# A feed-forward layer moved into the first preparation, and a second preparation without regrouped copies

### What is the reference?

```python
xn = _layernorm(x)
s = _L0_attn_ref(xn, gamma, w_qkv, w_out)          # l2-normalised rows, 8 heads of 128, causal
g = _silu(_L0_ffn_ref(xn, w_up, w_down))
x = x + s * g
xn = _layernorm(x)
s = _L1_attn_ref(xn, ...)                          # 16 heads of 8, two relative terms, Wo, layer norm
g = _silu(_L1_ffn_ref(xn, ...))                    # 16 experts, two per token, and a shared one
x = x + s * g

def _ternary_linear(x, w):                         # _L0_ffn_ref: up, exact GELU, down
    alpha = jnp.mean(jnp.abs(w))
    w_t = jnp.sign(w) * (jnp.abs(w) > 0.5 * alpha)
    rms = jnp.sqrt(jnp.sum(x * x, -1)) / jnp.sqrt(d)
    return (x / (rms + EPS)) @ w_t.T
```

### What was edited?

The feed-forward layer runs inside the first preparation, which goes in chunks of 512 tokens rather than 1024. The second normalisation's statistics are taken from the first's variance. The sum of squares is the diagonal of a product of the hidden values with themselves (high by high, high by low, low by high), cut out with the identity. The ternary weights are made on GpSimd. The silu is stored in S, and the first attention multiplies its result into it and adds it to X, batch by batch. The second preparation stores no regrouped copies and no normalised rows; the second attention loads each 128 tokens of the stacks four times (once for each place within four) and multiplies by a mask as wide as the tokens; the projection makes the normalised rows again on GpSimd. The cut diff:

```diff
@@ l0_prepare
+                def scaled(c):
+                    if c >= 2:
+                        dve.wait_ge(tp_ok, 2 * (c - 1))
+                    for i in range(KT):
+                        k = c * KT + i
+                        nc.vector.tensor_scalar(Z[:, c % 2, i, 1:DIM], X[:, k, 1:DIM], mv[:, k, 0:1], za[:, k:k + 1],
+                                                ALU.subtract, ALU.mult)
+                        u = nc.vector.tensor_scalar(U[:, c % 2, i], X[:, k, :], mv[:, k, 0:1], ub[:, k:k + 1],
+                                                    ALU.subtract, ALU.mult)
+                    u.then_inc(zu_ok, 1)
...
+                def keep(c):
+                    t = slice(c * KT, (c + 1) * KT)
+                    dve.wait_ge(dn_ok, c + 1)
+                    nc.vector.tensor_copy(S[:, t, :], DP[:, :].rearrange("p (t c) -> p t c", t=KT)).then_inc(y_ok, 1)
+                    step(nc.vector.tensor_tensor(diag[:, :, :], GR[:, :].rearrange("p (t c) -> p t c", t=KT),
+                                                 bc_mid(ident[:, :], KT), ALU.mult))
+                    nc.vector.tensor_reduce(ss[:, t], diag[:, :, :], AX.X, ALU.add).then_inc(y_ok, 1)
...
+                for c in range(1, NCK + 2):
+                    if c + 1 < NCK:
+                        scaled(c + 1)
+                    if 2 <= c < NCK:
+                        lows(c)
+                    if c <= 3:
+                        gammas(c - 1)
+                    if WP_AT <= c < WP_AT + 4:
+                        weights_low(c - WP_AT)
+                    if c >= 2:
+                        keep(c - 2)
+                dve.wait_ge(y_ok, 2 * NCK)
+                nc.vector.tensor_scalar(ss[:, :], ss[:, :], 1.0 / FF, None, ALU.mult).then_inc(rms_in, 1)
+                dve.wait_ge(rms_ok, 1)
...
+                for c in range(CH):
+                    t = slice(c * CT, (c + 1) * CT)
+                    nc.vector.tensor_tensor(S[:, t, :], S[:, t, :], bc_last(rr[:, t], P), ALU.mult).then_inc(pre_ok, 1)
...
+                def up(c):
+                    pe.wait_ge(tp_lo, 2 * c + 2)
+                    for f in range(FT):
+                        n = c * FT + f
+                        if n >= 3:
+                            pe.wait_ge(gelu_ok, n - 2)
+                        w = tu[:, f * P:(f + 1) * P]
+                        nc.tensor.matmul(UP[n % 3][:, :], w, UH[:, c % NU], start=True, stop=False)
+                        nc.tensor.matmul(UP[n % 3][:, :], w, UL[:, c % NU], start=False, stop=True).then_inc(up_ok, 1)
+                def down(c):
+                    pe.wait_ge(hl_ok, (c + 1) * FT)
+                    if c >= 1:
+                        pe.wait_ge(y_ok, 2 * c)
+                    for k in range(KT):
+                        o = slice(k * P, (k + 1) * P)
+                        for f in range(FT):
+                            hh, hl = Hh[:, c % 2, f, o], Hl[:, c % 2, f, o]
+                            first, last = f == 0, f == FT - 1
+                            nc.tensor.matmul(DP[:, o], hh, td[:, f, :], start=first, stop=False)
+                            nc.tensor.matmul(GR[:, o], hh, hh, start=first, stop=False)
+                            nc.tensor.matmul(GR[:, o], hh, hl, start=False, stop=False)
+                            nc.tensor.matmul(DP[:, o], hl, td[:, f, :], start=False, stop=last)
+                            mm = nc.tensor.matmul(GR[:, o], hl, hh, start=False, stop=last)
+                    mm.then_inc(dn_ok, 1)
...
+                for c in range(1, NCK + 2):
+                    if c < NCK:
+                        turned(c)
...
+                    if c <= NCK:
+                        up(c - 1)
+                    if c >= 2:
+                        down(c - 2)
@@ l0_attention
-                    nc.gpsimd.tensor_copy(S[:, bass.ds(b * LT, LT), :], Sb[:, :, :]).then_inc(s_kept, 1)
+                    t = bass.ds(b * LT, LT)
+                    nc.gpsimd.tensor_tensor(S[:, t, :], S[:, t, :], Sb[:, :, :], ALU.mult).then_inc(s_kept, 1)
+                    pool.wait_ge(s_kept, b + 1)
+                    nc.gpsimd.tensor_tensor(X[:, t, :], X[:, t, :], S[:, t, :], ALU.add)
@@ l0_ffn
-                        nc.vector.tensor_tensor(H2[:, c % 2, f, :], Hb[:, c % 2, f, :], Hb[:, c % 2, f, :],
-                                                ALU.mult).then_inc(sq_ok, 1)
...
-                        nc.vector.tensor_tensor(H2[:, c % 2, x, :], H2[:, c % 2, x, :], H2[:, c % 2, y, :],
-                                                ALU.add).then_inc(sq_ok, 1)
...
@@ l1_prepare
                         halves(d[:, :, :, c * 512:(c + 1) * 512], hs[:, n % 4], order, qk_out[n % 4])
-                        sp.wait_ge(hx_hi, n + 1)
-                        sp.wait_ge(hx_ok, n + 1)
-                        halves(dx[:, :, :, c, :], hx[:, n % 4], order, c, hx_out[n % 4])
-                    if c == NCK - 2:
-                        sp.wait_ge(xn_ok, CH)
-                        sp.dma_start(xn_d.rearrange("(t p) n -> p t n", p=P), XN[:, :, :]).then_inc(xn_out, 16)
...
-                        nc.vector.tensor_copy(*grouped(n % 4, 0)).then_inc(hx_hi, 1)
@@ l1_attention
-            return (dst.rearrange("p h (a j) -> p h a j", j=JG),
-                    src.unsqueeze(3).to_broadcast([P, H1, n, JG]),
-                    gm[:, :].unsqueeze(1).unsqueeze(1).to_broadcast([P, H1, n, JG]))
+            return dst, src, bc_mid(gmk[:, :], H1)
...
-                    wait_for(sp, kd_ok, b * LT)
+                def key_rows(b, q):
+                    wait_for(sp, kd_ok, b * LT + q - 1)
+                    o = slice(q * P, (q + 1) * P)
                     for j in range(JG):
-                        sp.dma_start(kc[32 * j:32 * j + 32], kg[b, j]).then_inc(kc_in, 16)
+                        sp.dma_start(kc[q % 2][32 * j:32 * j + 32], kg[b, :, :, o]).then_inc(kc_in[q % 2], 16)
+                def query_rows(b, t):
+                    wait_for(sp, qd_ok, b * LT + t)
+                    o = slice(t * P, (t + 1) * P)
+                    for j in range(JG):
+                        sp.dma_start(qc[32 * j:32 * j + 32], qg[b, :, :, o]).then_inc(qc_in, 16)
...
-                    nc.vector.tensor_tensor(*spread(kd[:, :, q * P:(q + 1) * P], kc[:, :, q * P // JG:(q + 1) * P // JG]),
-                                            ALU.mult).then_inc(kd_ok, 1)
+                    nc.vector.tensor_tensor(*spread(kd[:, :, q * P:(q + 1) * P], kc[q % 2]), ALU.mult).then_inc(kd_ok, 1)
@@ l1_project
-                sp.dma_start(XN[:, :, :], xn_d.rearrange("(t p) n -> p t n", p=P)).then_inc(xn_in, 16)
...
+                for t in range(TILES):
+                    i = nc.gpsimd.tensor_scalar(XN[:, t, :], X[:, t, :], mvx[:, t, 0:1], rstdx[:, t:t + 1],
+                                                ALU.subtract, ALU.mult)
```

More of the change, by code:

```diff
@@ L181, in l0_prepare @@
         woT = sb("woT", [P, H0, P], F32, st)
+        wupT = sb("wupT", [P, FF], F32, st)
+        wdnT = sb("wdnT", [P, FT, P], F32, st)
         cmf = sb("cmf", [P, 2, P], F32, st)
         eps = sb("eps0", [P, 1], F32, st)
-        tp = [pb(f"tp{i}", [P, 512], F32, st) for i in range(4)]
-        wp = [pb(f"wp{i}", [P, 512], F32, st) for i in range(2)]
+        tu = sb("tu", [P, FF], F16, st)
+        td = sb("td", [P, FT, P], F16, st)
+        ta = sb("ta", [P, FF], F32, st)
+        tb = sb("tb", [P, FF], F32, st)
@@ new lines, in l0_prepare @@
+        ones_f = sb("ones_f", [P, P], F32, st)
+        rs = sb("rs", [P, 2], F32, st)
+        thr = sb("thr", [P, 2], F32, st)
+        nthr = sb("nthr", [P, 2], F32, st)
+        Hb = sb("Hb", [P, 2, FT, 512], F32, st)
+        Hh = sb("Hh", [P, 2, FT, 512], F16, st)
+        Hl = sb("Hl", [P, 2, FT, 512], F16, st)
+        diag = sb("diag", [P, KT, P], F32, st)
+        ss = sb("ss", [P, TILES], F32, st)
+        rr = sb("rr", [P, TILES], F32, st)
+        tp = [pb(f"tp{i}", [P, 512], F32, st) for i in range(2)]
@@ L186, in l0_prepare @@
+        wp = pb("wp", [P, 512], F32, st)
+        UP = [pb(f"UP{i}", [P, 512], F32, st) for i in range(3)]
+        DP = pb("DP", [P, 512], F32, st)
+        GR = pb("GR", [P, 512], F32, st)
         x_in = [sem(f"x_in{c}") for c in range(CH)]
[L187 to L190, removed]
+        w_in, g_in, k_in, t_in = sem("w_in"), sem("g_in"), sem("k_in"), sem("tern_in")
@@ L191, in l0_prepare @@
+        dve_step = sem("p0_dve_step")
+        var_ok, std_ok, zu_ok = sem("var_ok"), sem("std_ok"), sem("zu_ok")
         tp_ok, tp_hi, tp_lo = sem("tp_ok"), sem("tp_hi"), sem("tp_lo")
         wp_ok, wp_hi, wp_lo = sem("wp_ok"), sem("wp_hi"), sem("wp_lo")
-        eps_ok, s_zero = sem("eps_ok"), sem("s_zero")
-        pool_ok, wg_step, wz_ok = sem("p0_pool"), sem("wg_step"), sem("wz_ok")
+        wg_ok, wz_ok = sem("wg_ok"), sem("wz_ok")
+        eps_ok, onef_ok, wsum_ok, tot_ok, thr_ok = (sem(n) for n in ("eps_ok", "onef_ok", "wsum_ok", "tot_ok", "thr_ok"))
@@ L195, in l0_prepare, with third @@
```

(174 more changed lines are left out.)

337 lines of the change are left out of this document (84 added, 253 removed).

### What did one profiled run look like?

The page is one execution under the profiler, slowest core; times in us unless marked ns, Lnnn a source line. Parts: engine busy times, 40 slices in busy tenths (PEclk is TensorE's granted clock), DMA queues, the critical chain, the costliest instruction groups (busy, mean ns, idle before and its releaser), DMA issues. The chain is left out here.

```text
span 1900.0 us, 80769 instructions
## 1 busy us (share of the span) xinstructions
PE 1608.2 (85%) x34082; PEld 1330.8 (70%) x34082; DVE 1540.4 (81%) x2819; ACT 1260.4 (66%) x2475; POOL 1212.0 (64%) x932
## 2 busy tenths in 40 slices
PE   1599999999554249899898998989989899749996
PEld 1377777777342139799898998989989899744553
DVE  7777777777887488999989899999999999365556
ACT  1366666666454339788787887978878788625443
POOL 3054445545564127878787887878878788717843
PEclk9999999999776669999999999999999999969998
DMA  3000000000004930110011100111001100040001
GB/s 105 1 2 1 0 0 0 0 0 1 1 1 148 326 71 9 31 33 21 19 29 31 33 20 19 29 32 32 21 16 32 31 16 4 11 133 1 1 1 45
DMA packets 119582, 62.07 MB, mean 33 GB/s; under 512 B 58720, under 2 KB 116576, under 8 KB 119296
## 3 DMA queue, kind: packets, MB, share of 16 engines
q1 hardware_dynamic: 118064, 55.28, 10.6%
q0 software_dynamic: 672, 2.10, 0.3%
q10 hardware_dynamic: 560, 0.26, 0.1%
HBM read 32.06 MB, written 25.56 MB: 30 GB/s over the span
## 5 line engine op out<-in xcount | busy, mean ns | idle before, releaser
L1257 POOL TENSOR_TENSOR PL<-PF,PH 128x512 f16<-128x512 f32 x512 | 665.6, 1316 | 185.6 <-ACT PF L1383 184.9
L1381 ACT ACTIVATE PH<-B 128x512 f16<-128x512 f32 x512 | 305.7, 597 | 113.0 <-PE B L1327 113.0
L1402 DVE TENSOR_TENSOR S1L<-A,S1H 128x512 f16<-128x512 f32 x512 | 332.5, 680 | 52.8 <-ACT S1H L1373 52.7
L1373 ACT CAST S1H<-A 128x512 f16<-128x512 f32 x512 | 303.2, 592 | 89.6 <-PE A L1303 89.0
L1322 PEld LDWEIGHTS B<-qd,toep_bwd 128*128 128x128 f16 x8192 | 280.3, 96 | 62.8 <-issue 3.0
L395 POOL TENSOR_TENSOR PL<-PF,PH 128x384 f16<-128x384 f32 (+1 forms) x192 | 190.9, 995 | 202.0 <-ACT PF L438 198.0
L1327 PE MATMUL B<-idh,S1L 128*128 128x64 f16 x4096 | 310.2, 194 | 0.0
L1327 PE MATMUL B<-idh,S1H 128*128 128x64 f16 x4096 | 309.6, 193 | 0.2 <-issue 0.2
L1383 ACT ACTIVATE PF<-B 128x512 f32<-128x512 f32 x512 | 303.4, 593 | 0.7
L1409 DVE TENSOR_REDUCE mq<-S1H 128x16 f32<-128x2048 f16 x128 | 290.9, 2273 | 0.0
L1322 PE MATMUL B<-qd,toep_bwd 128*128 128x32 f16 x8192 | 285.6, 177 | 0.0
(11 more groups left out here) (268 smaller groups left out, 4147.5 us busy)
## 6 DMA issues: line engine op xcount, KB each, us to landing
q_stack<-hs SPq DMA_DIRECT2D x16, 256.0 KB, 3.6
q_groups<-hx SPq DMA_DIRECT2D x16, 256.0 KB, 3.3
k_stack<-hs SPq DMA_DIRECT2D x16, 256.0 KB, 3.3
k_groups<-hx SPq DMA_DIRECT2D x16, 256.0 KB, 3.3
S<-k_groups SPq DMA_DIRECT2D x32, 128.0 KB, 2.8
qst<-q_stack SPq DMA_DIRECT2D x16, 256.0 KB, 3.0
kbd<-k_stack SPq DMA_DIRECT2D x64, 64.0 KB, 2.1
S<-q_groups SPq DMA_DIRECT2D x32, 128.0 KB, 2.8
```

The costliest lines, as they stand in the source:

```text
L1257: nc.gpsimd.tensor_tensor(PL[:, g, r, :, o], PF[:, j % NP32], PH[:, g, r, :, o], ALU.subtract).then_inc(pl_ok, 1)
L1373: nc.scalar.copy(S1H[:, t % 2, :, i * KC:(i + 1) * KC], A[i % NA][:, :].rearrange("p (h c) -> p h c", h=H1)).then_inc(s1_hi, 1)
L1381: nc.scalar.activation(PH[:, g, r, :, half * QC:(half + 1) * QC], bank, ACT.Exp, scale=SM1)
L1402: nc.vector.tensor_tensor(S1L[:, t % 2, :, o], A[i % NA][:, :].rearrange("p (h c) -> p h c", h=H1), S1H[:, t % 2, :, o], ALU.subtract).the ...
```

### How fast was the old version?

| | us |
|---|---|
| time, median of 3 (lowest, highest) | 1894.88 (1894.84, 1896.95) |
| the profiled execution's own time | 1901.74 |
| its span | 1900.0 |
| first product of the first attention starts | 79.6 |
| first up product of the feed-forward layer starts | 486.4 |
| last addition to X of the feed-forward layer starts | 574.8 |
| first key spread of the second attention starts | 673.9 |
| last product with the spread keys starts | 1622.2 |

### What happened to the run time?

The kernel now needs 4.1% less time.

The kernel after takes 1817.99 us (median of 4 runs, 1817.64 to 1821.91); the kernel before took 1895.91 us beside it. The ratio is 0.9593, with a 95% interval of 0.9577 to 0.9610. That is 78 us less, inside the stated range and 23 us more than the 1795 us forecast.

A forecast was written before the change was run, and what follows sets the result against it. Bounds by stretch: VectorE in the old feed-forward, stores in the second preparation, TensorE in the second attention except batch-change waits. 1894.9 - 50 - 28 - 25, about 1792 us, 3 back for the gate: 1795 us, range 1765 to 1832.

The forecast's parts named there:

- The feed-forward layer: First layer: moved into the first preparation, about 127 us in place of 79.6 + 98, so about 50 us less.
- The longer gate step: First layer's gate, now longer: gives 3 us back in the sum.
- the squares on VectorE bound the old stretch: Old feed-forward stretch, 486 to 557 us: VectorE sets the pace, squares and sums taking 32.3 and 30.8 of 71 us.
- The second preparation: Held by its stores from 600 us; halving their bytes starts the first key spread some 28 us sooner.
- VectorE and ScalarE would set its pace: Second preparation with halved bytes: both engines, at nearly 5 us a chunk, set about 40 us.
- The second attention: TensorE waits at batch changes for key spreads and low halves; shorter spreads give 3.5 us at seven changes, about 25.
- The size of a spread: Second attention, key spread of 3138 ns: dense halves should take between a third and three quarters of it.
- The recomputed rows: Normalised rows made again rather than kept: they stay off the path.
- The way to a slower end: TensorE chunks of 14 us at half clock, gathers 10 us late per change: about 1935 us; slower has chance 0.04.
- the fourfold gathers: Second attention's loads: the fourfold traffic fits a queue about 0.1 busy; in the slower case 10 us late per change.

### Why was the prediction right, and which term of it was wrong?

The main cause of the 78 us is that the feed-forward layer no longer has a stretch of its own: it runs where VectorE had done most of the work and the other engines little. The first layer's change without the second's made the kernel 41 us faster (1856.6 us against 1897.9), and by the first key spread of the second attention it was 55 us ahead; 11.7 of these were lost again in a second attention whose code was unchanged. The second cause is the bytes of the second preparation: with the stacked queries and keys stored a second time to DRAM, which brings the 8.4 MB of the regrouped copies back and none of the regrouping work, the kernel took 1840.6 us, 23 more. In the traces the four terms add up to the 84.0 us between the spans, 6 more than between the medians, as the profiled execution of the kernel before was 6 us over its median: -55.3 first layer, -29.8 second preparation, -5.1 second attention, +6.2 behind it.

- **The feed-forward layer, forecast 50 us less: right, and a little more.** The merged preparation was forecast to end at 127 us and the first attention starts at 112.2 us. A stretch of 98 us of its own went, for 32.6 us more there. The longer gate step took 4.6 us back in the first attention (381.7 to 386.3 us between the first and the last query product), forecast as 3: VectorE waits 12.8 us in place of 8.1 for GpSimd's last use of the sums. That leaves 60.8 us, of which 55.3 show at the first key spread; the other 5.5 were not traced.
- **That the squares on VectorE bound the old stretch: right, but they were not the gain.** With the diagonal in the old place, the kernel was only 6 us faster (13 by the first key spread, as TensorE was next); the move with the squares left on VectorE took 1829.6 us, 12 more than the kernel after and 22 more by the first key spread. There the move without the diagonal is worth some 34 us: the overlap is the larger part, the diagonal the smaller.
- **The second preparation, forecast 28 us less by halving the bytes of its stores: right.** The first key spread is 29.8 us sooner than with the first layer's change alone, and storing the stacks a second time gave 22.8 of it back. That VectorE and ScalarE would set its pace was half right: ScalarE at 9.1 to 9.9 of 10 us and the queue at about 1.0 run level.
- **The second attention, forecast 25 us less: the step that failed.** It was read from the trace that TensorE waits at a batch change for the key spreads on VectorE and for the low halves behind them, and that shorter spreads give 3.5 us back at each change. The spreads did get shorter, 3.00 to 1.90 us in the mean, and the attention only by 5.1 us; from the first jump's stall to the last one's, five batches, the two kernels took 599.9 and 597.2 us. The releaser in the row was wrong: at six of the seven changes TensorE stands at the jump back of its own loop. Near 1150 us of the kernel before it stood until 1151.8, while the spread it needed had ended at 1134.6, and with the first layer's change alone, the attention's code and spreads as before, the same six stalls carry no name at all (21.1 us). With the loop written out the kernel took 1807.3 us, with the spreads cut to 4 of 128 tokens 1810.8 us, with both 1765.6 us: 11, 7 and 52 us less. Two limits lie over each other at each change with a jump, the jump itself and VectorE's backlog, and to take from one alone gives little. The Trainium skill's page "Runtime: NRT & Kernel Launch", section "Instruction fetch mechanics", says that a taken branch whose target is not in the small window held breaks the sequential prefetch and stalls the engine for a fetch. The traces agree: with the spreads cut short six stalls of 3.6 us and six of 1.3 us for six jumps, a 16 KB packet of the instruction queue in each of the longer six, and no such stall with the loop written out. The stall is not the whole price: the granted clock behind it was 0.50 for some 7 us (1180 to 1187 us of the kernel after).
- **The size of a spread, forecast between a third and three quarters: right.** The shortest went from 2285 to 1212 ns for 2048 elements a partition. The page "VectorE: DVE Perf Modes" of the Trainium skill, section "Side-by-side: where the cycles go for N=2048 bf16", gives about 2293 ns at one and 1224 ns at two elements a cycle. The two shortest agree; the medians (2968 and 1906) lie above both.
- **The recomputed rows, forecast off the path: wrong by 6 us.** Behind the second attention the kernel after loses 6.2 us. GpSimd makes the rows in 32 steps, 791 ns in the median and 25.8 us together, and VectorE stands 7.0 us until they are done; TensorE's products of the projection then wait 14.9 us for VectorE in place of 7.9. This is read from the traces; no run takes the recomputing away.
- **The way to a slower end did not come.** TensorE's granted clock in the merged preparation was 0.90 of full speed from 20 to 70 us and 1.00 (2.4 GHz) from 70 to 100 us, where the feed-forward stretch of before had 0.75; and the fourfold gathers put the queue at 0.23 busy in place of 0.11, and no wait of TensorE between 604 and 1545 us names a load.

The recomputed rows' price, as the longest wait of TensorE in the projection (total, times, longest), after, 1566 to 1640 us:

```profile
PE pc L1590 <- DVE S L1647: 14.9, 1, 14.9
```

The same wait before, 1652 to 1725 us:

```profile
PE pc L1578 <- DVE S L1635: 7.9, 1, 7.9
```

### What carries over to other kernels?

Look for a stretch that one engine bounds and for another stretch that leaves that engine's partners idle: merging the two is worth more than making the first cheaper. Where an engine stands still at the edge of a loop, check by the times whether the named releaser is what that instruction needs, look for a packet of the instruction queue in the gap, and compare with a pass that has no jump. Two limits at one place must be tried together before either is called small.

### What did the runs show that was not expected?

- What a jump back in TensorE's loop costs depends on the build. In five of the seven kernels with the loop TensorE stands 3.3 to 4.0 us and some products later 0.7 to 2.2 us more; in the kernel before and in the move with the squares it stands once, 4.5 to 4.8 and 3.8 to 4.5 us. The packets differ in the same way. In the five the next instruction packet starts 3.5 us or more after TensorE stopped and ends 1.1 to 2.2 us after it went on; in the two, two packets lie within 1.4 us of each other at the stop, and the whole program loads 255 of them and not 258. So the place of the jump's target among the packets is the likely reason; no run shifts it alone.
- The same code of the second attention took 948.3 us in the kernel before, 952.3 us with only the diagonal changed ahead of it and 960.0 us with the new first layer ahead of it; the new attention took 943.2 us, and 933.9 us in the build with the squares. In the first three the standing at the six jumps adds up to much the same, 27.7, 26.4 and 28.8 us. The granted clock does not: in the 20 us at each jump it was 0.83 to 0.91 before and 0.74 to 0.83 in the other two. A part of the differences lies in the attention's start. A change in one stage is therefore read best at the end of that stage, not from the whole time.
- A dense multiply is not faster everywhere: the query spread on GpSimd went from 3602 to 4077 ns as its operands became dense, while the same change took VectorE's from 2968 to 1906 (medians).
- VectorE's products with the identity in the second attention got longer without being changed, 1981 to 2305 ns in the mean; the median hardly moved (2185 to 2198), the longest went from 2917 to 3406. Why stays open.
